# A macaron transformer layer on eight cores: scratch rows of a bias moved, and three bias columns loaded later

**Profiler page.** One profiled execution on the slowest core, in us unless ns is written; L12 is line 12 of the kernel. 1 busy time (PEld: TensorE's weight loads), 2 busy tenths in 40 slices (PEclk: granted clock), 3 DMA queues, 4 the chain that ended last, 5 costly groups with the idle time before them and its releaser, 6 DMA issues.

```text
span 3628.1 us, 58749 instructions; the slowest of 8 cores (3590.8 to 3628.1 us)
## 1 busy us (share of the span) xinstructions
PE 3303.2 (91%) x23558; PEld 2301.6 (63%) x23558; DVE 2488.6 (69%) x4638; ACT 1768.6 (49%) x2462; POOL 255.3 (7%) x466
## 2 busy tenths in 40 slices
PE   0378999999999999988899987999999999999998
PEld 0265777777777777743343434777777777777775
DVE  2677777776666766559998895766666666666664
ACT  4674444444444444448887763444444444444442
POOL 0000000000000000014443431000000000000000
PEclk9999999999999999999998898999999999999999
DMA  7863321111111111441232234301100011111100
GB/s 207 253 207 121 136 98 36 36 36 36 36 36 36 42 36 36 94 99 53 82 104 74 78 93 123 93 36 42 36 36 36 36 36 36 41 57 38 36 24 36
DMA packets 82462, 254.41 MB, mean 70 GB/s; under 512 B 9233, under 2 KB 13329, under 8 KB 81682
## 3 DMA queue, kind: packets, MB, share of 16 engines
q1 hardware_dynamic: 74624, 241.20, 20.5%
q0 software_dynamic: 4160, 8.39, 1.5%
q10 hardware_dynamic: 3410, 1.07, 0.1%
HBM read 196.10 MB, written 62.91 MB: 71 GB/s over the span
## 4 chain that ended last, share of the span: by engine, by line
PE 77%; DVE 11%; ACT 6%; DMA 3%; issue 2%; SPq 2%; POOL 0%; DVEq 0%; POOLq 0%; ACTq 0%
PE ps L623 24%; PE ps L504 22%; PE ps L496 21%; PE ps L995 5%; PE ps L1118 2%; SPq L116 2%; DMA stg<-wut 1%; PE ps L444 1%; DVE hring L531 1%; DVE kv L1040 1%; DVE xr L635 1%; PE ps L962 1%; DVE kk L1087 1%; DVE stg L354 1%; ACT xnt L971 1%
## 5 line engine op out<-in xcount | busy, mean ns | idle before, releaser
L496 PE MATMUL ps<-aq,wg 128*128 128x256 bf16 x8192 | 987.9, 274 | 21.1 <-DVE wu L359 11.2
L504 PE MATMUL ps<-aq,wu 128*128 128x256 bf16 x8192 | 980.8, 273 | 8.9 <-DVE hring L531 8.9
L623 PE MATMUL ps<-wd,hring 128*128 128x512 fp8e4 x4096 | 954.8, 381 | 21.4 <-ACT hring L600 10.5
L496 PEld LDWEIGHTS ps<-aq,wg 128*128 128x128 fp8e4 x8192 | 802.4, 98 | 187.2 <-issue 28.2
L504 PEld LDWEIGHTS ps<-aq,wu 128*128 128x128 fp8e4 x8192 | 802.1, 98 | 106.9 <-issue 12.6
L525 ACT ACTIVATE pp<-pp 128x512 f32<-128x512 f32 x512 | 321.9, 629 | 920.0 <-DVE pp L518 918.6
L518 DVE TENSOR_TENSOR pp<-ps,cgb 128x512 f32<-128x512 f32 x512 | 351.9, 687 | 604.6 <-PE ps L496 602.6
L623 PEld LDWEIGHTS ps<-wd,hring 128*128 128x128 bf16 x4096 | 401.4, 98 | 426.1 <-issue 30.7
L535 ACT ACTIVATE pp<-hring 128x512 f32<-128x512 f32 x512 | 322.3, 629 | 283.2 <-DVE hring L531 283.2
L531 DVE TENSOR_TENSOR hring<-ps,pp 128x512 f32<-128x512 f32 x512 | 351.6, 687 | 156.9 <-PE ps L504 116.8
L600 ACT CAST hring<-tq 128x512 bf16<-128x512 int32 x512 | 311.0, 618 | 157.3 <-DVE tq L590 157.3
(11 more groups left out here) (136 smaller groups left out, 2499.6 us busy)
## 6 DMA issues: line engine op xcount, KB each, us to landing
stg<-wut SPq DMA_DIRECT2D x20, 1024.0 KB, 15.2
stg<-wgt SPq DMA_DIRECT2D x16, 1024.0 KB, 19.0
stg<-wdt SPq DMA_DIRECT2D x16, 1024.0 KB, 7.5
xr<-x SPq DMA_DIRECT2D x32, 512.0 KB, 8.2
x1s<-xr SPq DMA_DIRECT2D x32, 512.0 KB, 3.0
xt<-x1s SPq DMA_DIRECT2D x32, 512.0 KB, 7.0
xrb<-x1s SPq DMA_DIRECT2D x32, 512.0 KB, 4.9
x2s<-xrb SPq DMA_DIRECT2D x32, 512.0 KB, 3.5
```

The lines of the kernel that those rows point to most:

```text
L496: last = te.matmul(out=ps[:, g_bank[k], t2 * CT:(t2 + 1) * CT], lhsT=WG[:, ic, i0:i0 + 128], rhs=aq[c % 2][:, ic, :], start=(ic == 0), sto ...
L504: last = te.matmul(out=ps[:, u_bank[k], t2 * CT:(t2 + 1) * CT], lhsT=WU[:, ic, i0:i0 + 128], rhs=aq[c % 2][:, ic, :], start=(ic == 0), sto ...
L623: last = te.matmul(out=bank(4 + hf), lhsT=hq[sl][:, i2, t2 * 128:(t2 + 1) * 128], rhs=WD[:, 2 * pr + i2, hf * 512:(hf + 1) * 512], start=( ...
```

**Starting point.**

| what | before |
| --- | --- |
| median of 3 runs (lowest to highest) | 3840.21 us (3613.22 to 3916.81) |
| the profiled execution's own time | 3629.3 us |
| span of its slowest core | 3628.1 us |
| spans of the eight cores | 3590.8 to 3628.1 us |
| TensorE busy, share of the span | 3303.2 us, 91% |
| VectorE busy | 2488.6 us, 69% |
| ScalarE busy | 1768.6 us, 49% |

**Task.**

```python
x = x + 0.5 * ffn(layernorm(x))      # gate, up: 1024 -> 4096; down: 4096 -> 1024
x = x + attn(layernorm(x))           # running sums over the 4096 rows, three projections, output projection
x = x + 0.5 * ffn(layernorm(x))      # the same weights again
# ffn: weights rounded to -1, 0, 1 times mean(|w|); activations rounded to 8 bits by their row's maximum
gate = silu(bitlinear(x, w_gate)); up = bitlinear(x, w_up); y = bitlinear(gate * up, w_down)
# attn: K = exp(x Wk1 + bk1), Q = sigmoid(x Wq1 + bq1), K2 = sigmoid(0.02/32 * (x_prev Wk2 + bk2))
S = cumsum(K * x) / (cumsum(K) + 1e-6);  O_ar = S * Q;  E = x - O_ar_prev
O_ma = cumsum(K2 * E) * q_act(Q_prev);   out = (O_ar + O_ma) Wproj + bproj
```

**Modification.** The scratch rows of the projection's bias (`brow`, `brem`, `bh`) lay in the bytes of `xd`, `qx`, `aq` and their neighbours, and the first uses of `xd`, `aq` and `cgb` waited for them. They now lie in the bytes of `pp`, `tq` and `s2b`, and the first uses of all the feed-forward phase's buffers wait for `t_bp3`. The three bias columns are loaded by SyncE's queue in step 2 of chunk 4 (the fifth) and scaled in step 2 of chunk 5, where before ScalarE's queue loaded them at the start and VectorE scaled them at once.

```diff
-    for i, b in enumerate((bq1, bk1, bk2)):
-        se.dma_start(out=bsb[:, 8 * i:8 * i + 8], in_=b.ap().rearrange("(j p) -> p j", p=128),
-                     allow_slow_non_contiguous=True).then_inc(d_b.h, 16)
-        d_b.n += 16
-    V.need((d_b, d_b.n))
-    V.did(ve.tensor_scalar(out=bsb[:, 0:8], in0=bsb[:, 0:8], scalar1=0.5, scalar2=None, op0=ALU.mult))
-    t_bias = V.did(ve.tensor_scalar(out=bsb[:, 16:24], in0=bsb[:, 16:24], scalar1=0.5 * K2SCALE,
-                                    scalar2=None, op0=ALU.mult))
-
-    brow = at("brow", [1, D], F32, O_KEEP + 8192)
-    brem = at("brem", [1, D], F32, O_KEEP + 14336)
-    bh = [at(f"bh{i}", [1, D], BF16, O_KEEP + 18432 + i * 2048) for i in range(3)]
+    t_bias = []
+
+    def bias_load():
+        for i, b in enumerate((bq1, bk1, bk2)):
+            sy.dma_start(out=bsb[:, 8 * i:8 * i + 8], in_=b.ap().rearrange("(j p) -> p j", p=128),
+                         allow_slow_non_contiguous=True).then_inc(d_b.h, 16)
+            d_b.n += 16
+
+    def bias_scale():
+        V.need((d_b, d_b.n))
+        V.did(ve.tensor_scalar(out=bsb[:, 0:8], in0=bsb[:, 0:8], scalar1=0.5, scalar2=None, op0=ALU.mult))
+        t_bias.append(V.did(ve.tensor_scalar(out=bsb[:, 16:24], in0=bsb[:, 16:24], scalar1=0.5 * K2SCALE,
+                                             scalar2=None, op0=ALU.mult)))
+
+    brow = at("brow", [1, D], F32, O_XR + 12288)
+    brem = at("brem", [1, D], F32, O_XR + 16384)
+    bh = [at(f"bh{i}", [1, D], BF16, O_XR + a) for i, a in enumerate((20480, 22528, 16384))]
...
-    xd_free, dg_free, qx_free = [t_bh], [None], [t_iofree]
-    aq_free, cg_free = [[t_bh, t_bp3], [t_bh, t_bp3]], [t_bp3, t_bp3]
+    xd_free, dg_free, qx_free = [None], [None], [t_iofree]
+    aq_free, cg_free = [None, None], [None, None]
...
+        if k == 2 and (c, p) == (4, 2):
+            bias_load()
+        if k == 2 and (c, p) == (5, 2):
+            bias_scale()
...
-    ffn_phase(x_hbm, x1_hbm, no_tok, True, start_extra, gate_a, lambda pr: t_tern[2, pr], abs_free[0])
+    ffn_phase(x_hbm, x1_hbm, no_tok, True, start_extra, gate_a, lambda pr: t_tern[2, pr], [abs_free[0], t_bp3])
```

**After the run.** Change in run time: -0.35%.

The median of seven runs after is 3597.34 us (3595.53 to 4047.58), that of seven runs before 3840.21 us (3607.35 to 4137.74). The ratio of the other runs is 0.9965, with a 95% interval of 0.9948 to 0.9982. Of the 3609 us before (the middle of the three fastest runs), that is a gain of 12.6 us (6.5 to 18.8 us).

The account below looks back on a forecast made before the run. The start was taken to wait for weights, the up load following ScalarE's gate sums. The 14.87 us wait removed plus 1 to 2 us for the columns made about 16 us; 3613.22 less 16 gives 3597 us, range 3575 to 3840 us.

Parts of the forecast that it names:

- The wait goes, and the last sum ends near 67 us instead of 82 us: At the start: without the first aq copy's 14.87 us wait, ScalarE's 13.4 us of work moves up by that much.
- the transfer engines nearly empty: At the start, while the first aq copy waits: transfer engines' busy share 0.26 from 60 to 80 us.
- The columns leave the start too, the pieces land earlier; 1 to 2 us more: At the start: without the three bias columns' loads the gate weight pieces land earlier, counted as 1 to 2 us more.
- The figure of 4.8 us: At the start: transfer time of the bias columns' queue, 3.2% of the first 150 us.
- The up load hands it on, and nothing later catches up: After the gate sums: the transfer-bound up weight load passes on the about 16 us, and nothing later catches up.
- Three issues block SyncE's queue some 20 us in the fifth chunk: Fifth chunk: column loads block SyncE's queue while a residual load waits, eating the gain: 3617 us; slower by over 2%: 0.03.
- The upper end of the range: Whole kernel: 3840 us, set high because three runs of the same program lay between 3613.22 and 3916.81 us.

**Why the prediction's direction held, and where its sum was off.**

The forecast was 3597 us: 3613.22 us, the fastest of three runs before, less 16 us. The four fastest of seven runs after took 3595.53 to 3597.34 us. The gain was 12.6 us by the ratio of runs (6.5 to 18.8) and 11.8 us by the mean span of the dies whose four cores were all granted a clock of 0.982 or more (3601.9 to 3590.1 us; spans below are of this kind). Direction and mechanism held; the sum was some 4 us too large. That 3597 us came out almost to the microsecond is luck: 3613.22 us lay some 4 us above the 3609.11 us in the middle of the three fastest of seven runs before, and this cancelled the 4 us too many in the gain.

**The main cause.** At the start ScalarE, which has to sum the gate weights before the up weights are asked for, stood in front of its first copy into `aq` until three small bias rows had been carried away from bytes that `aq` shares. These transfers were asked for behind sixteen 1 MB gate pieces and landed behind them: on every core the copy began 0.5 to 0.7 us after the last gate piece had landed. The idle time was 14.87 us on core 1 and 13.05 us in the mean of eight cores, and only then did ScalarE do its last sums, with the transfer engines empty. The kernel before, core 1, during the wait and from the copy to the asking for the up weights (after the stretch and its length come the busy times of TensorE, its weight loads, VectorE, ScalarE and GpSimd, then the granted clock, the share of the transfer engines and GB/s):

```profile
54.00:68.80 14.80, 0.00 (x0) 0.00 (x0) 0.00 (x0) 0.00 (x0) 0.00 (x0) 1.00 0.75 249
68.80:86.00 17.20, 1.57 (x10) 1.27 (x10) 3.69 (x8) 12.96 (x13) 0.00 (x0) 1.00 0.00 1
```

From the landing of the last gate piece to the asking for the up weights 17.9 us passed before and 6.1 us after, in the mean of eight cores: 11.8 us less, as much as the spans fell. With the rows moved alone, and everything else as before, the span was 3590.1 us, just as with the whole change. With the rows left in place but their transfer asked for by GpSimd's queue it was 3591.7 us; with the transfer made six times, so that the copy came 15.9 us later, 3616.7 us, 14.8 us more. So the wait had two parents, the shared bytes and the place behind the gate pieces, and taking either away is enough.

**"The wait goes, and the last sum ends near 67 us instead of 82 us."** This was the term that was mis-sized: it counted the copy's whole 14.87 us as the gain of the sums, and 11.8 us were gained. On that core the sums were reduced at 69.03 us instead of 82.16 us, 13.1 us earlier, and in the mean of eight cores 12.4 us (79.83 to 67.48), of which 0.6 us were an earlier landing of the gate pieces in that execution. The step that failed is that it shifted ScalarE's 13.4 us of work as a block. That holds only while all the work's inputs are there, and the wait lasted just until they were. In the kernel after, the last sum starts on all eight cores out of an idle time that the landing of a gate piece ended, and the sums are reduced 2.1 us behind the last landing; what ScalarE no longer waits for the bias rows, it partly waits for the pieces (3.4 us on core 1). The forecast called the transfer engines nearly empty, by a share of 0.26 from 60 to 80 us; that mean mixes 0.61 up to the last landing with 0.00 behind it. It also took the idle time of one core, and one of the longest of the eight (10.87 to 14.89 us).

**"The columns leave the start too, the pieces land earlier; 1 to 2 us more."** Not seen. With the columns moved and the rows left the span was 3603.3 us, against 3601.9 us before; with the columns left and the rows moved, the whole gain was there. Nor did the pieces land earlier: the last one landed at 65.94 us before, 65.37 us with the change, 67.70 us with the columns moved alone and 67.28 us with the rows moved alone. VectorE's 33.95 us of idle time looked the largest on the timeline and cost nothing: without it VectorE waits 22.02 us for ScalarE's first normalized rows instead (core 1). The figure of 4.8 us was also misread: the queue's 3.2% of the first 150 us was put down to the columns, but 2.0% remained without them, for the first input rows; the columns' part was 1.2% of 150 us, 1.8 us.

**"The up load hands it on, and nothing later catches up."** Right. The start of the chunks was 11.4 us earlier at the first and 12.0 us from the fifth to the last of the first feed-forward layer, and the end 11.8 us.

**"Three issues block SyncE's queue some 20 us in the fifth chunk"**, the strongest way to a slower time, did not come. They held it for 5.9 us there, and the residual rows behind them were asked for 36 us before they were used. Why two of the issues took 13.47 us at the start and 5.5 us here is open: the share of the transfer engines was 0.94 there (core 1) and 0.88 here (core 2), and another engine issued them. The 12 us of gain stood before and after those chunks unchanged.

**The upper end of the range**, 3840 us, came from the spread of three runs, not from a term of the sum; the terms that failed moved the time by 4 us. The forecast and the measured median both lie 243 us below the median before, 3840.21 us, and the change makes only about 12 of these.

**What to carry to other kernels.**

A short wait on an engine that does the sums, or whatever the next large load hangs on, can be worth most of its length, while a much longer idle time of an engine whose results are not yet needed is worth nothing: follow each wait to the transfer that it delays. Scratch that shares bytes with a buffer of the start-up path makes that path wait for the slowest reader of the scratch; here a 6 KB transfer stood behind 16 MB. When a wait is taken away, the gain ends where the next input lands, so look for that landing before writing down the whole wait. Milestones of single executions are best compared from that landing too, since it moved by up to 2.3 us from one execution to the next.

**What the runs showed of the hardware that was not expected.**

A transfer of three rows of 2 KB was asked for on SyncE's queue at 53.49 us in the mean, although on core 1 the rows were ready near 41 us, because the issues of the sixteen gate pieces held that queue for 53.98 us there:

```profile
1.07 53.98 SPq L116 DMA_DIRECT2D stg<-wgt  x16
```

It landed 13.0 us later (the copy that waited for it began at 66.53 us), right behind the last gate piece. On GpSimd's queue the same transfers were asked for at 41.13 us and had all landed 8.1 us later, 18 us ahead of the last gate piece, with the transfer engines just as busy. The Trainium skill, "DMA: Bandwidth & Descriptors", section "Issuing engines are not separate DMA queues", says that all issuing engines' transfers run on the same 16 engines and that another issuing engine saves only the time to initiate, usually small beside the transfer. Here the time to initiate was not small, 12.4 us in the asking, and it was not all: the landing was 5 us quicker as well. What in the queue held the small transfer back behind the pieces was not tested.

Of the three columns of 1024 single elements each the first landed 17.8 us and the other two 23.9 and 29.3 us after their issue at the start, on core 1; in the fifth chunk all three took 6.8 to 6.9 us. The transfer engines were busy in both places (0.94 from 2.5 to 16 us, 0.89 from 521 to 528 us); where the difference comes from was not tested.
